# A transformer layer in float32: the second FFN product turned from features on partitions to tokens on partitions

### What is the reference?

```python
def layer(x, t_emb, ...):
    xn = modulate(layernorm(x, ln1_w, ln1_b), t_emb @ wt_attn + bt_attn)
    ...                                  # q, k, v, 16 heads of 16, softmax
    x = x + (out @ wo + bo)
    xn = modulate(layernorm(x, ln2_w, ln2_b), t_emb @ wt_ffn + bt_ffn)
    h = gelu(xn @ w1 + b1)
    return x + (h @ w2 + b2)
```

### Which lines change?

The roles in the second product are exchanged: 128 tokens of `hid_high` or `hid_low` are stationary, and the 256 columns of `w2` move. The result has tokens on partitions, in four PSUM banks of a group (half of each is used). The transposes, the copy on ScalarE and the tile `mlp_out_t` are gone. VectorE adds each bank of 128x256 to the residual directly, and does so ahead of the next group's splits. `b2` is now a row that is broadcast to all partitions by a DMA; GpSimd adds it to the residual, one tile of 128x256 at a time, after the second layer norm has read that tile.

```diff
-                  "Y": FC, "Z": 1}
-        ON_VECTOR = ("turn", "out", "O", "Z")
+                  "Y": FC}
+        ON_VECTOR = ("turn", "out", "O", "Y")
...
         def outputs(tg, *chunks):
-            return [("Y", tg, c, f) for f in chunks for c in range(DC)]
+            return [("Y", tg, t, f) for f in chunks for t in range(4)]
...
         for tg in range(1, TG):
-            tail_work += (hidden(tg, 0, 1) + pieces(("Z", tg - 1, 0), ("Z", tg - 1, 1)) +
-                          hidden(tg, *range(2, FC)) + outputs(tg, *range(FC)))
-        tail_work += pieces(("Z", TG - 1, 0), ("Z", TG - 1, 1))
+            tail_work += hidden(tg, *range(FC)) + outputs(tg, *range(FC))
...
+            for dst, src in ((bo_all, bo), (b2_all, b2)):
+                sp.dma_start(dst[:, :], src.partition_broadcast(P)).then_inc(bo_in, 16)
...
-            for tg in range(TG):
-                for pr in range(2):
-                    sp.wait_ge(*finished(("Z", tg, pr)))
-                    t = 4 * tg + 2 * pr
-                    sp.dma_start(out_tiles[:, t:t + 2, :], x_sb[:, t:t + 2, :]).then_inc(out_stored, 16)
+            for t in range(0, NT, 2):
+                sp.wait_ge(*finished(("Y", t // 4, t % 4 + 1)))
+                sp.dma_start(out_tiles[:, t:t + 2, :], x_sb[:, t:t + 2, :]).then_inc(out_stored, 16)
...
+            def add_b2(b):
+
+                pool.wait_ge(xhat2_ready, TB * (b + 1))
+                for t in range(TB * b, TB * (b + 1)):
+                    nc.gpsimd.tensor_tensor(x_sb[:, t, :], x_sb[:, t, :], b2_all[:, :], ALU.add).then_inc(b2_added, 1)
...
             for tg in range(TG):
                 if tg == 2:
+                    add_b2(0)
                     root2(1)
                 for c in range(DC):
                     split(("N", tg, c))
+            add_b2(1)
...
-                    _, tg, c = item
-                    f, feats = piece, slice(c * P, (c + 1) * P)
+                else:
+                    _, tg, t = item
+                    f, tokens = piece, slice(t * P, (t + 1) * P)
                     pe.wait_ge(hid_ready, tg * FC + f + 1)
-                    last = three_products(to, (w2_high[:, f, feats], w2_low[:, f, feats]),
-                                          (hid_high[:, f, :], hid_low[:, f, :]), f == 0, f == FC - 1)
+                    last = three_products(to[:, 0:D], (hid_high[:, f, tokens], hid_low[:, f, tokens]),
+                                          (w2_high[:, f, :], w2_low[:, f, :]), f == 0, f == FC - 1)
                     if f == FC - 1:
-                        last.then_inc(act_psum, 1)
-                else:
-                    _, tg, pr = item
-                    pe.wait_ge(*finished(("Y", tg, DC - 1)))
-                    for t in range(2):
-                        for c in range(DC):
-                            at = (2 * pr + t) * P
-                            last = nc.tensor.transpose(to[:, t * D + c * P:t * D + (c + 1) * P],
-                                                       mlp_out_t[:, c, at:at + P], ident[:, :])
-                    last.then_inc(dve_psum, 1)
+                        last.then_inc(dve_psum, 1)
...
-                elif kind == "Y":
-                    if which and part == 0:
-                        act.wait_ge(dve_psum, place["Z", which - 1, 1])
-                    nc.scalar.activation(mlp_out_t[:, part, :], src, ACT.Identity,
-                                         bias=cols[:, B2 + part:B2 + part + 1]).then_inc(act_done, 1)
...
-                    t = 4 * which + 2 * part
-                    nc.vector.tensor_tensor(x_sb[:, t:t + 2, :], src.rearrange("p (t d) -> p t d", d=D),
-                                            x_sb[:, t:t + 2, :], ALU.add).then_inc(dve_done, 1)
+                    t = 4 * which + part
+                    dve.wait_ge(b2_added, t + 1)
+                    nc.vector.tensor_tensor(x_sb[:, t, :], src[:, 0:D], x_sb[:, t, :], ALU.add).then_inc(dve_done, 1)
...
             for tg in range(1, TG):
+                for t in range(4):
+                    read_bank(("Y", tg - 1, t))
                 for f in range(FC):
                     split_hidden(tg, f)
-                    if f == 3:
-                        for pr in range(2):
-                            read_bank(("Z", tg - 1, pr))
-            for pr in range(2):
-                read_bank(("Z", TG - 1, pr))
+            for t in range(4):
+                read_bank(("Y", TG - 1, t))
```

More of the change, by code:

```diff
@@ L16 @@
 TERMS = [(0, 0), (0, 1), (1, 0)]
-LN_W, LN_B, BT, COND, BQ, BK, B1, B2, BV = (0, 12), (2, 14), (4, 16), 8, 20, 22, 24, 32, 34
-NFIRST, NCOLS = 12, 36
+LN_W, LN_B, BT, COND, BQ, BK, B1, BV = (0, 12), (2, 14), (4, 16), 8, 20, 22, 24, 32
+NFIRST, NCOLS = 12, 34
 def layer_program(nc, x, cond, ln1_w, ln1_b, ln2_w, ln2_b, wq, bq, wk, bk, wv, bv, wo, bo,
@@ L84, in layer_program @@
         bo_all = sb("bo_all", [P, D], F32)
+        b2_all = sb("b2_all", [P, D], F32)
         ident = sb("ident", [P, P], F32)
@@ L114, in layer_program @@
         hid_full = sb("hid_full", [P, 4, 512], F32)
-        mlp_out_t = sb("mlp_out_t", [P, DC, 512], F32)
-        sb("rest_of_parts", [P, 1024], F32)
+        sb("rest_of_parts", [P, 2048], F32)
         wt_sb = attn0[:, :, :].rearrange("p t d -> p (t d)").rearrange("p (l c n) -> p l c n", l=2, c=DC)
@@ L150, in layer_program @@
         rsum_ready = sem("rsum_ready")
-        bo_added, w_high_made, w_split = sem("bo_added"), sem("w_high_made"), sem("w_split")
+        bo_added, b2_added, w_high_made, w_split = sem("bo_added"), sem("b2_added"), sem("w_high_made"), sem("w_split")
         stats2_step, var2_ready, std2_ready, rstd2_ready = (
@@ L378, in _ @@
             for at, vec in ((LN_W[1], ln2_w), (LN_B[1], ln2_b), (BT[1], bt_ffn), (BQ, bq), (BK, bk),
-                            (B1, b1), (B2, b2), (BV, bv)):
+                            (B1, b1), (BV, bv)):
                 load_rows(other_rows, at - NFIRST, vec, other_rows_in)
@@ L397, in _ @@
                 load_head(sp, p, h)
-            sp.dma_start(bo_all[:, :], bo.partition_broadcast(P)).then_inc(bo_in, 16)
+            for dst, src in ((bo_all, bo), (b2_all, b2)):
+                sp.dma_start(dst[:, :], src.partition_broadcast(P)).then_inc(bo_in, 16)
             sp.dma_start(wo_sb[:, :, :], wo.rearrange("(c k) n -> k c n", k=P)).then_inc(wo_in, 16)
@@ L410, in _ @@
                         load_head(sp, p + SLOTS, h)
-            for tg in range(TG):
-                for pr in range(2):
-                    sp.wait_ge(*finished(("Z", tg, pr)))
-                    t = 4 * tg + 2 * pr
-                    sp.dma_start(out_tiles[:, t:t + 2, :], x_sb[:, t:t + 2, :]).then_inc(out_stored, 16)
-            sp.wait_ge(out_stored, 16 * 2 * TG)
+            for t in range(0, NT, 2):
+                sp.wait_ge(*finished(("Y", t // 4, t % 4 + 1)))
+                sp.dma_start(out_tiles[:, t:t + 2, :], x_sb[:, t:t + 2, :]).then_inc(out_stored, 16)
+            sp.wait_ge(out_stored, 16 * NT // 2)
         @block.gpsimd
@@ L448, in add_bo @@
             def add_bo(b):
-                pool.wait_ge(bo_in, 16)
+                pool.wait_ge(bo_in, 32)
                 pool.wait_ge(xhat_ready, TB * (b + 1))
@@ L517, in _ @@
             modulation(0)
-            pe.wait_ge(other_rows_in, 16 * 8)
+            pe.wait_ge(other_rows_in, 16 * 7)
             nc.tensor.transpose(psum[:, 6, 0:NCOLS - NFIRST], other_rows,
@@ L806, in _ @@
                     read_bank(("N", tg, c))
-            for c in range(DC):
-                read_bank(("Y", 0, c))
             for tg in range(1, TG):
@@ L811, in _ @@
                     gelu(tg, f)
-                for c in range(DC):
-                    read_bank(("Y", tg, c))
         @block.vector
```

### What did one profiled run look like?

One profiled execution on the slowest core, in us unless ns is written; L12 is line 12 of the kernel. 1 busy time (PEld: TensorE's weight loads), 2 busy tenths in 40 slices (PEclk: granted clock), 3 DMA queues, 4 the chain that ended last, 5 costly groups with the idle time before them and its releaser, 6 DMA issues.

```text
span 542.4 us, 7826 instructions
## 1 busy us (share of the span) xinstructions
PE 522.0 (96%) x2876; PEld 247.8 (46%) x2876; DVE 409.1 (75%) x770; ACT 338.4 (62%) x624; POOL 83.9 (15%) x82
## 2 busy tenths in 40 slices
PE   7879999999999999999999999999999999999996
PEld 4353543333333333333334443334333368778885
DVE  5546988999998789999878999999992048445270
ACT  1321347877877778788777777888788861514141
POOL 0500980000001250000121003720000001500000
PEclk9787988999999999999999999999999999999999
DMA  8078300404314041340404132240000000010011
GB/s 276 16 117 160 141 2 1 59 2 58 45 17 59 2 57 20 43 59 1 60 1 60 15 46 30 31 60 1 2 2 1 1 2 0 1 39 23 17 40 39
DMA packets 12093, 21.75 MB, mean 40 GB/s; under 512 B 2164, under 2 KB 8728, under 8 KB 11544
## 3 DMA queue, kind: packets, MB, share of 16 engines
q1 hardware_dynamic: 11120, 19.82, 21.8%
q10 hardware_dynamic: 936, 1.44, 0.8%
HBM read 6.44 MB, written 2.10 MB: 16 GB/s over the span
## 4 chain that ended last, share of the span: by engine, by line
PE 89%; DVE 5%; ACT 4%; issue 1%; DVEq 0%; ACTq 0%
PE psum L665 23%; PE psum L636 20%; PE psum L628 16%; PE psum L648 12%; PE psum L544 7%; PE psum L555 3%; DVE neg_half L896 3%; PE psum L586 3%; ACT probs L751 2%; PE psum L568 2%; ACT out_t L791 1%; PE psum L594 1%; PE psum L575 1%; PE psum L496 1%; PE psum L562 1%
## 5 line engine op out<-in xcount | busy, mean ns | idle before, releaser
L896 DVE TENSOR_REDUCE neg_half<-psum 128x1 f32<-128x512 f32 x512 | 321.1, 683 | 38.8 <-PE psum L636 35.2
L751 ACT ACTIVATE probs<-psum 128x512 f32<-128x512 f32 x512 | 269.1, 604 | 73.8 <-PE psum L648 73.6
L648 PE MATMUL psum<-stack 49*128 49x512 f32 x512 | 185.9, 454 | 1.4
L636 PE MATMUL psum<-stack 48*128 48x512 f32 x512 | 174.1, 449 | 5.5 <-issue 3.1
L636 PEld LDWEIGHTS psum<-stack 48*128 48x128 f32 x512 | 80.2, 187 | 149.9 <-ACT probs L751 72.9
L665 PE MATMUL psum<-probs,v_sb 128*17 128x512 f32 x1024 | 136.4, 605 | 0.3 <-ACT probs L751 0.2
L648 PEld LDWEIGHTS psum<-stack 49*128 49x128 f32 x512 | 79.3, 186 | 35.6 <-ACT probs L751 29.2
L628 PE MATMUL psum<-xn_of,w_high 128*128 128x512 f32 x128 | 41.4, 404 | 1.2 <-DVE x_sb L931 1.2
L966 DVE CAST stack<-hid_full 128x512 fp32r<-128x512 f32 x32 | 14.7, 461 | 36.6 <-ACT hid_full L759 36.5
L437 POOL CAST parts<-full 128x512 fp32r<-128x512 f32 x12 | 7.3, 610 | 219.8 <-ACT full L729 186.9
L759 ACT ACTIVATE hid_full<-psum,cols 128x512 f32<-128x512 f32 x32 | 21.7, 689 | 29.6 <-PE psum L628 29.6
(11 more groups left out here) (79 smaller groups left out, 355.5 us busy)
## 6 DMA issues: line engine op xcount, KB each, us to landing
stack<-parts SPq DMA_DIRECT2D x93, 128.0 KB, 4.4
w_sb<-in_L_cond_w SPq DMA_DIRECT2D x2, 1024.0 KB, 7.4
out_dram<-x_sb SPq DMA_DIRECT2D x8, 256.0 KB, 2.2
x_sb<-in_x SPq DMA_DIRECT2D x3, 512.0 KB, 7.3
x_sb<-in_x ACTq DMA_DIRECT2D x1, 512.0 KB, 3.5
attn<-in_L_cond_wt_attn ACTq DMA_DIRECT2D x1, 512.0 KB, 6.6
attn<-in_L_cond_wt_ffn SPq DMA_DIRECT2D x1, 512.0 KB, 8.0
stack<-neg_max_t SPq DMA_DIRECT2D x32, 4.0 KB
```

What stands on the lines that cost most here:

```text
L636: nc.tensor.matmul(psum[:, bank["M", unit, side, h], :], stack_side(p, h, KS, 0)[:, qc * P:(qc + 1) * P], stack_side(p, h, KS, 1)[:, side ...
L648: nc.tensor.matmul(psum[:, bank["E", step, j], :], stack_side(p, h, KS + 1, 1)[:, kc * P:(kc + 1) * P], queries[:, half, :, :], start=True ...
L751: nc.scalar.activation(probs[:, step % PROBS, j, :], psum[:, bank["E", step, j], :], ACT.Exp, scale=SCALE).then_inc(act_done, 1)
L896: nc.vector.tensor_reduce(neg_half[:, p % 2, side, TB * h + qc:TB * h + qc + 1], psum[:, bank["M", unit, side, h], :], axis=AX_X, op=ALU.m ...
```

### How long did it take before?

| what | value |
|---|---|
| median of three runs | 543.76 us (542.32 to 543.96) |
| the profiled execution: its own time, its span | 544.22 us, 542.4 us |
| TensorE matmuls busy | 522.0 us, 96% of the span |
| VectorE busy | 409.1 us, 75% |
| ScalarE busy | 338.4 us, 62% |
| GpSimd busy | 83.9 us, 15% |
| TensorE busy from 442 to 476 us, 476 to 494, 494 to 517, 517 to 543 | 32.83 of 34.00 us, 18.00 of 18.00, 23.00 of 23.00, 20.92 of 26.00 |
| granted clock of TensorE in those stretches | 1.00, 1.00, 1.00, 0.98 |

### What was predicted before the run?

TensorE was taken to bound the last 70 us. Transposes (2.6 us), the wait (1.17) and the end (about 2.0) gave 5.8 us off; with 0.6 allowed for imperfect overlap, 538.6 us, 5.2 less, between 536.8 and 541.9.

### Faster or slower?

The edit saved 0.61% of the run time.

The changed kernel takes 540.42 us (median; 538.18 to 541.82) against 542.97 us for the kernel before in the same comparison (542.32 to 544.34). The ratio is 0.9939, with a 95% interval from 0.9913 to 0.9965: faster by 3.3 us (the two medians lie 2.55 us apart). The profiled executions lie 6.4 us apart (spans 542.4 and 536.0 us), nearly twice as much. One has to see first which part of that is the change.

What follows compares the result with a forecast made beforehand.

Steps and rivals of the forecast that it cites:

- Three groups of transposes inside TensorE's row: In the last 70 us: three removed groups of eight transposes stand inside TensorE's row, 0.87 us each, 2.6 us together.
- The wait of 1.17 us for VectorE's read of the first transposes: TensorE stood still for VectorE's read of the first transposes; this one wait of 1.17 us should go as well.
- The end, 2.0 us off: From 536.22 to 539.09 us, copies, transposes and a 512-column add give way to a 256-column add and few matmuls: about 2.0 us saved.
- The pace of the new product: Second product: 384 matmuls of 256 columns cost the same by columns, 44.2 us; 0.6 us allowed for imperfect load overlap.
- The "0.115": Second product: predicted time in us of each 256-column matmul, by columns; 384 of them take 44.2 us.
- The bias on GpSimd and the reads of four banks: GpSimd's bias additions and the reads of four banks were expected to cost nothing on the path.
- The other side, 551 us at 0.150 us a matmul: Second product: fp32r weights load more slowly or overlap only in part, costing 13.4 us more; chance of slower 0.09.

### Why was the prediction right, and which term was too small?

The change made the kernel 3.3 us faster (ratio 0.9939, interval 0.9913 to 0.9965). The forecast was 5.2 us less and a time of 538.6 us; the measured time is 540.42 us, inside the range of 536.8 to 541.9. The main cause of the gain is that transposes, copies and the waits on them left TensorE's path, 6.4 us in all; the main cause of its being smaller than forecast is that the second product itself became 2.5 us slower. The terms below are measured over the last 100 us, from the end of attention to the end of the kernel, which took 104.08 us before and 100.63 after:

- **Three groups of transposes inside TensorE's row, 2.6 us off.** Right: after the change one unbroken row of 456 matmuls leads to the last add, so what left TensorE's row came off the time. This is read from the trace; no run takes these transposes away alone.
- **The wait of 1.17 us for VectorE's read of the first transposes, gone.** Right, but it was counted alone. The product now holds four PSUM banks instead of two, so in the kernel's assignment of banks the third of the four sets of transposes that feed the next groups' norm has to take the bank of the first, and TensorE waits 0.43 us for ScalarE to empty it. That wait was not foreseen.
- **The end, 2.0 us off.** The mechanism was right; it was 2.6 us: from the start of the last matmul to the end it took 5.93 us before and 3.32 after. The missing 0.6 us are a VectorE add. The prediction's chain ended at 539.09 us with one add of 512 columns, but the last store also waits for a second one, which runs until 539.68. With the last token group alone in the new form, and its bias added at a quiet time, the kernel took 540.68 us (ratio 0.9948), and the last 100 us were 1.8 us shorter: the new end less the slower product of that group.
- **The pace of the new product, 0.6 us in all for a load that is not wholly hidden.** This is the step that was mis-sized: it cost 2.5 us. The prediction had read 0.106 us for a load of 128x128 with two columns moving, and 0.109 for a transpose, against 0.115 for 256 columns, and concluded that load and stream overlap and that the load fits. They overlap, but not to the last nanosecond: the pace is 0.120 us where half of a 512-column matmul is 0.1134, and 384 matmuls pay the difference. The "0.115" hid part of this: it was the mean over both products, and the second alone ran at 0.2269 us for 512 columns.
- **Load, orientation or a fixed cost?** With 512 columns moving in the new orientation the product fell back to 0.227 us a matmul, and with 256 in the old one it showed the new pace, 0.120 us, and the added cost, 2.15 us over the last 100 us: the orientation is not it. With 64 stationary columns instead of 128 beside 256 moving ones the pace fell to 0.1134 us and the whole 2.5 us went: a fixed cost per matmul is thereby ruled out. With 64 beside 512 moving it did not fall (0.230 us). Since stationary columns are also the output's partitions, halving the load halved these too. The load, whose own records shrank from 0.192 to 0.134 us, is the likelier of the two, but they were not separated; nor does a run show how a load that takes 0.106 us can stick out beside a stream of 0.1134.
- **The bias on GpSimd and the reads of four banks, nothing.** Right. In the changed kernel too GpSimd's additions slowed VectorE's splits beside them (a cast took 0.96 us instead of 0.43), but TensorE's row has no wait for them.
- **The other side, 551 us at 0.150 us a matmul.** It did not come; the pace rose by 6.5 ns, not by 35.

That the time came so near its forecast is in part luck: the errors of +1.9 us (pace), +0.4 (new wait) and -0.6 (end) partly cancel, and the kernel before measured 542.97 us in the comparison, where the forecast set out from 543.76.

By the Trainium skill, page "TensorE: Matmul & The Clock Gate", section "LDWEIGHTS (loading the stationary operand)", 128 stationary columns take 128 / 1.2 = 106.7 ns; the trace agrees (0.106 us). By the formula in its section "Back-to-back issue gap" the isolated gap of 256 columns is 256 / 2.4 + 2.5 = 109.2 ns, an estimate beside which such a load would be just hidden; the section itself says that in a stream of load and matmul pairs both set the spacing. The trace agrees with that and shows more than the formula: half of a 512-column matmul is 0.1134 us, and the pair with 256 columns 0.120.

The profiled spans fell by 6.4 us, nearly twice the change. 2.95 us of that lie in attention, where the change shortens nothing, and whose last transposes started anywhere from 435.4 to 439.8 us in seven of the eight kernels profiled (444.4 in the eighth).

### What carries over to other kernels?

To turn a product so that its result comes out the way it is needed removes transposes and copies, but where the moving side shrinks from 512 to 256 columns, ask whether the load is still hidden with room to spare; here a load that measures 0.106 us by itself did not quite fit beside a stream of 0.113. The end of the one last group was worth as much as the three groups of transposes inside the row (2.6 us each): behind the last matmul nothing hides the copies, transposes and adds, while with small last pieces three adds of four ran beside matmuls. Measure such a change from the last instruction that it doesn't touch, not by the span.

### What did the runs show of the hardware?

- Bias additions of GpSimd on SBUF (128x256, in float32) slow VectorE's work on SBUF beside them, and are slowed too. With them beside the splits, VectorE's cast went from 0.43 to 0.96 us and its subtract from 0.69 to 1.11, and an addition took 1.02 us where the same four, put off to a quiet time, took 0.71. The Trainium skill, "GPSIMD Engine Reference", section "Key points", says that GpSimd shares its SBUF interfaces with VectorE and contends with VectorE instructions in a 2-port mode or with two SBUF inputs; the subtract, which has two, agrees. The cast has one, and no row here shows its mode.
- With the last group alone in the new form, a wait of 2.74 us was followed by 3.65 us of matmuls at 0.43 us instead of 0.23, the lower of the two clock levels (granted clock 0.65 over the 4.9 us behind the wait), and the 78 matmuls behind it took 1.54 us longer than behind the wait of 1.17 us in the kernel before, where the clock stayed at 1.00. The same four additions, put off to a quiet time, took both losses away: 105.35 us became 102.29.
- With 512 columns moving, 64 stationary columns were not faster than 128 but 0.003 us slower (0.230 to 0.227). No run explains that, nor why the hidden layer's matmuls of 512 columns with a load of the same size came every 0.233 us in the kernel before and the second product's every 0.227.
